# Cross-attention block on one core: the setup reordered with q ahead of k, gathers split by batch, and the first pair's shift added to the scores by a second product

### Which function is being tuned?

```python
xq = layer_norm(x, qn_w, qn_b)
ctx = layer_norm(context, cn_w, cn_b)
q = (xq @ q_w).reshape(B, N, H, D)
kv = (ctx @ kv_w).reshape(B, M, 2, H, D)
k, v = (kv[:, :, 0], kv[:, :, 1])
attn = jnp.einsum('bnhd,bmhd->bhnm', q, k) * scale
attn = jnp.where(xa_mask[:, None, :, :], neg, attn)
attn = jax.nn.softmax(attn, axis=-1)
out = jnp.einsum('bhnm,bmhd->bnhd', attn, v).reshape(B, N, C)
x = x + out @ proj_w + proj_b
h = layer_norm(x, n2_w, n2_b)
h = jax.nn.gelu(h @ fc1_w + fc1_b, approximate=False) @ fc2_w + fc2_b
return x + h
```

### What does the change do?

In the setup, x and the q weights are loaded first, and q is projected ahead of k and v; the small vectors come in one transfer. For the first pair, q's high parts are stored first, and the gathers into QR and QM are done for the first batch and then for the second, in halves of the columns. The shift of the first pair is transposed to 17 rows in SBUF for each batch (`first_shift`) and added by a second product with a matrix `pick` of 17 rows that selects a head's row, accumulated onto the score product. GpSimd copies this pair's mask into QM. In the first pair's body the second pair's transposes, k and q projections come behind later score products than before. Weights of the MLP are split partly in the loop's first pair.

```diff
+        FIRST_RB = (A[2], A[3], F[1])
+        FIRST_VP = A[0]
+        FIRST_SHT = F[0]
...
             load_ctx(0)
-            load_xa(0)
-            for dst, src in ((raw_kv, kv_w), (raw_q, q_w)):
-                sp.dma_start(dst[:], src.rearrange("(k p) n -> p k n", p=P)).then_inc(qkv_loaded, 16)
             load_mask(0)
-            for dst, src in ((raw_w1, fc1_w), (raw_w2, fc2_w)):
-                sp.dma_start(dst[:], src.rearrange("(k p) n -> p k n", p=P)).then_inc(mlp_loaded, 16)
-            for qq in range(2):
-                for i in range(4):
-                    rows = slice(32 * i + 16 * qq, 32 * i + 16 * qq + 16)
-                    sp.dma_start(raw_p[rows], proj_w.rearrange("(q g i d) c -> q i d g c", q=2, g=G, i=4)[qq, i]).then_inc(pw_loaded, 16)
+            sp.dma_start(raw_w1[:], fc1_w.rearrange("(k p) n -> p k n", p=P)).then_inc(fc1_w_loaded, 16)
+            sp.dma_start(raw_w2[:], fc2_w.rearrange("(k p) n -> p k n", p=P)).then_inc(fc2_w_loaded, 16)
+            sp.dma_start(raw_p[:], proj_w).then_inc(pw_loaded, 16)
+            load_xa(1)
             load_ctx(1)
-            load_xa(1)
-            store_k(0)
-            store_q(0, 0)
-            store_q(0, 1)
-            gather_q_for_maxima(0)
-            gather_k_for_scores(sp, 0)
-            gather_q_for_scores(0)
+            store_q_high(0, 0)
+            store_q_high(0, 1)
+            gather_q_for_maxima(0, slice(0, N), first_loaded)
+            store_q_low(0, 0)
+            store_q_low(0, 1)
+            gather_k_for_maxima(sp, 0, first_loaded)
+            gather_q_for_scores(0, slice(0, N), first_qm_loaded)
+            gather_q_for_maxima(0, slice(N, TN), qr_loaded)
+            gather_q_for_scores(0, slice(N, TN), qm_loaded)
...
+            def pick_rows():
+
+                pool.memset(pick[:].bitcast(F32), 0.0).then_inc(pick_done, 1)
+                pool.wait_ge(pick_done, 1)
+                pool.affine_select(out=pick[:, :, 0:M], in_=pick[:, :, 0:M].bitcast(F32),
+                                   compare_op=ALU.not_equal, fill=1.0, base=0,
+                                   pattern=[[-1, H], [0, M]], channel_multiplier=1).then_inc(pick_done, 1)
+                pool.affine_select(out=pick[:, :, M:MX], in_=pick[:, :, M:MX].bitcast(F32),
+                                   compare_op=ALU.not_equal, fill=-BIG, base=-H,
+                                   pattern=[[0, H], [0, 1]], channel_multiplier=1).then_inc(pick_done, 1)
+
+            def first_mask_for_scores(b):
+                pool.wait_ge(mask_loaded, 16)
+                toks = slice(b * N, (b + 1) * N)
+                for n in range(2):
+                    heads = slice(n * (H // 2), (n + 1) * (H // 2))
+                    pool.tensor_copy(QM[0:M, heads, toks], mask_u8[:, b].unsqueeze(1).to_broadcast([M, H // 2, N])).then_inc(mask_qk, 1)
...
             rstd_x(0)
+            first_mask_for_scores(0)
+            first_mask_for_scores(1)
+            pick_rows()
...
+            def first_shift_rows(b):
+                if b == 0:
+                    act.wait_ge(first_shift_mm, 1)
+                else:
+                    act.wait_ge(shiftT_mm, 1)
+                act.activation(first_shift[:, b * N:(b + 1) * N], FIRST_SHT[0:H + 1, b * N:(b + 1) * N],
+                               ACT.Copy).then_inc(first_shift_done, 1)
+
+            act.dma_start(vec_rows[:], vectors).then_inc(vecs_loaded, 16)
+            act.dma_start(raw_kv[:], kv_w.rearrange("(k p) n -> p k n", p=P)).then_inc(kv_w_loaded, 16)
...
+            act.wait_ge(vecs_done, 2)
+            weight_high(qw_hi, raw_q, q_w_loaded, 0, q_w_hi_done)
+            weight_high(kvw_hi, raw_kv, kv_w_loaded, 2, kv_w_hi_done)
...
+            act.wait_ge(q_bias_done, 1)
+            q_high(0, 0)
+            mlp_weight_high(1)
+            q_high(0, 1)
+            act.wait_ge(kv_bias_done, 1)
             k_high(0)
-            q_high(0, 0)
-            q_high(0, 1)
-            act.wait_ge(pat_done, 2)
-            gather_k_for_maxima(act, 0)
+            act.wait_ge(k_hi_done, G)
+            store_k_part(act, 0, k_hi, k_hi_stored)
             proj_weight_high()
-            for n in range(8):
+            act.wait_ge(k_lo_done, G)
+            store_k_part(act, 1, k_lo, k_lo_stored)
+            mlp_weight_high(2)
+            mlp_weight_high(3)
+            act.wait_ge(pat_done, 1)
+            gather_k_for_scores(act, 0, first_qm_loaded)
+            for n in range(4, 8):
                 mlp_weight_high(n)
-            mask_for_scores(0)
-            shift_rows(0)
-            spread_shift(act, 0)
+            first_shift_rows(0)
...
-                    if prep and p == 3:
+                    if not mlp and p == 3:
+                        first_shift_rows(1)
+                    if prep and p == (3 if mlp else 6):
                         k_high(j + 1)
-                    if prep and p == 5:
+                    if prep and p == (5 if mlp else 9):
                         q_high(j + 1, 0)
-                    if prep and p == 9:
+                    if prep and p == (9 if mlp else 11):
...
+            def first_shifts(b, done):
+                ts = slice(b * TB, (b + 1) * TB)
+                dve.wait_ge(max_done, RBANKS // 2 * (b + 1))
+                dve.tensor_scalar(shift[:, H, ts], shift[:, 0, ts], GONE, None, ALU.is_gt).then_inc(done, 1)
+                dve.wait_ge(done, 1)
+                dve.tensor_scalar(shift[:, 0:H, ts], shift[:, 0:H, ts], FLOOR, -1.0, ALU.max, ALU.mult).then_inc(done, 1)
...
+            q_low(0, 0)
+            fc1_weight_low(0)
+            q_low(0, 1)
             k_low(0)
-            dve.tensor_copy(KR[:].rearrange("p h b m -> p (h b) m"), pat_r[0:RROWS].to_broadcast([RROWS, H * NB, MX])).then_inc(pat_done, 1)
-            q_low(0, 0)
-            q_low(0, 1)
-            dve.wait_ge(bias_mm, 2)
-            dve.tensor_copy(bv[:], ST[0][0:MX, 0:C]).then_inc(setup_done, 1)
-            dve.wait_ge(setup_done, QKV_READY)
-            v_values(0)
+            dve.wait_ge(bv_mm, 1)
+            dve.tensor_copy(bv[:], ST[0][0:MX, 0:C]).then_inc(bv_done, 1)
+            dve.wait_ge(bv_done, 1)
+            v_values(0, FIRST_VP)
+            fc1_weight_low(1)
             ln_stats(1)
             ln_moments(1)
             proj_weight_low()
-            for n in range(4):
-                mlp_weight_low(n)
             fc1_bias_evacuate()
-            for r in range(RBANKS):
-                row_max(0, r)
-            shifts(0)
+            for r in range(RBANKS // 2):
+                row_max(0, r, FIRST_RB)
+            first_shifts(0, first_max_shift)
+            for r in range(RBANKS // 2, RBANKS):
+                row_max(0, r, FIRST_RB)
+            first_shifts(1, shift_done)
             normalise_ctx(1)
             normalise_x(1)
+            fc1_weight_low(2)
...
+                if first is not None:
+                    if r == 0:
+                        pe.wait_ge(first_loaded, FIRST_LOADS)
+                        pe.wait_ge(mask_max, 1)
+                    if r == RBANKS // 2:
+                        pe.wait_ge(qr_loaded, FIRST_QR_LOADS)
+                    if r >= 3:
+                        pe.wait_ge(max_done, r - 2)
...
+            def first_shift_transposes(b):
+
+                if b == 0:
+                    pe.wait_ge(first_max_shift, 2)
+                else:
+                    pe.wait_ge(shift_done, 2)
+                for t in range(b * TB, (b + 1) * TB):
+                    last = pe.transpose(FIRST_SHT[0:H + 1, t * P:(t + 1) * P], shift[:, :, t], ident[:])
+                last.then_inc(first_shift_mm if b == 0 else shiftT_mm, 1)
...
+            def first_scores(p):
+
+                b, hp = divmod(p, H // 2)
+                if p == 0:
+                    pe.wait_ge(pick_done, 3)
+                    pe.wait_ge(first_qm_loaded, 6 * 16)
+                if p == H // 2:
+                    pe.wait_ge(qm_loaded, FIRST_QM_LOADS)
+                if hp == 0:
+                    pe.wait_ge(mask_qk, 2 * (b + 1))
+                    pe.wait_ge(first_shift_done, b + 1)
+                if p >= 2:
+                    pe.wait_ge(exp_done, p - 1)
+                for i in range(2):
+                    h = 2 * hp + i
+                    dst = ST[p % 2][0:MX, i * N:(i + 1) * N]
+                    pe.matmul(dst, KM[0:SHIFT, h, b], QM[0:SHIFT, h, b * N:(b + 1) * N], start=True, stop=False)
+                    last = pe.matmul(dst, pick[:, h], first_shift[:, b * N:(b + 1) * N], start=False, stop=True)
...
-            cT(0)
-            xT(0, 1)
-            xT(0, 0)
-            pe.wait_ge(cT_lo_done, 1)
-            pe.wait_ge(setup_done, 2 + 1)
-            k_proj(0)
-            pe.wait_ge(setup_done, 2 + 1 + 2)
-            q_proj(0, 0)
-            q_proj(0, 1)
             pe.wait_ge(bv_in_done, KC)
             for k in range(KC):
                 last = pe.matmul(ST[0][0:MX, 0:C], bv_in[:, k], raw_kv[:, k, C:],
```

(234 more changed lines are left out.)

259 lines of the change are left out of this document (127 added, 132 removed).

### Where does the old version spend its time?

One profiled execution on the slowest core, in us unless ns is written; L12 is line 12 of the kernel. 1 busy time (PEld: TensorE's weight loads), 2 busy tenths in 40 slices (PEclk: granted clock), 3 DMA queues, 4 the chain that ended last, 5 costly groups with the idle time before them and its releaser, 6 DMA issues.

```text
span 793.9 us, 17013 instructions
## 1 busy us (share of the span) xinstructions
PE 758.0 (95%) x5615; PEld 638.2 (80%) x5615; DVE 602.3 (76%) x1379; ACT 562.2 (71%) x781; POOL 181.2 (23%) x185
## 2 busy tenths in 40 slices
PE   6748899999999999999999999999999999999998
PEld 6636779788787978888797978879797887879687
DVE  5737787888787878878887878878778887868453
ACT  4608677887777777786777778677777778777732
POOL 3312214130321314031131412122141303112130
PEclk9759899999999999999999999999999999999999
DMA  7766749485675939476594948667493957749100
GB/s 243 152 101 156 87 142 137 128 139 125 148 107 159 141 116 142 112 153 115 150 124 139 132 114 154 111 154 111 149 148 116 140 120 147 108 122 134 32 28 26
DMA packets 89479, 100.47 MB, mean 127 GB/s; under 512 B 9061, under 2 KB 63577, under 8 KB 89433
## 3 DMA queue, kind: packets, MB, share of 16 engines
q1 hardware_dynamic: 88694, 99.55, 64.8%
q10 hardware_dynamic: 754, 0.53, 0.3%
HBM read 69.22 MB, written 30.83 MB: 126 GB/s over the span
## 4 chain that ended last, share of the span: by engine, by line
PE 46%; issue 22%; DVE 12%; DMA 10%; POOL 3%; ACT 3%; SPq 2%; POOLq 0%; DVEq 0%; ACTq 0%
PE A L865 13%; PE F L865 10%; PE A L944 4%; PE ST L935 4%; DMA xin<-in_x 4%; DVE shift L665 3%; DMA sd<-cT_lo 3%; PE ST L917 2%; PE A L960 2%; PE F L989 2%; DVE o_tok L713 2%; PE F L991 2%; PE F L990 2%; DMA QR<-qd 1%; DVE xT_hi L637 1%
## 5 line engine op out<-in xcount | busy, mean ns | idle before, releaser
L507 ACT ACTIVATE probs<-ST 78x512 f32<-78x512 f32 x256 | 137.5, 587 | 61.4 <-PE ST L935 59.1
L989 PE MATMUL F<-w_hi,g_hi 128*128 128x256 f32 x480 | 138.5, 288 | 0.0
L991 PE MATMUL F<-w_hi,g_lo 128*128 128x256 f32 x480 | 133.8, 279 | 0.0
L990 PE MATMUL F<-w_lo,g_hi 128*128 128x256 f32 x480 | 133.8, 279 | 0.0
L527 ACT ACTIVATE QM<-mask_u 77x2048 fp32r<-77x2048 uint8 x64 | 116.9, 1897 | 0.0
L593 DVE TENSOR_TENSOR g_lo<-g_f,g_hi 128x512 fp32r<-128x512 f32 x128 | 88.3, 690 | 32.8 <-ACT g_hi L541 30.0
L424 POOL TENSOR_TENSOR xin<-xin,projb 128x1024 f32<-128x1024 f32 x16 | 38.1, 2384 | 319.8 <-DVE g_lo L593 288.8
L935 PE MATMUL ST<-QM,KM 127*78 127x256 f32 x512 | 94.1, 295 | 3.9 <-ACT probs L507 2.0
L989 PEld LDWEIGHTS F<-w_hi,g_hi 128*128 128x128 f32 x480 | 90.3, 188 | 6.2 <-issue 6.2
L990 PEld LDWEIGHTS F<-w_lo,g_hi 128*128 128x128 f32 x480 | 90.5, 189 | 0.0
L935 PEld LDWEIGHTS ST<-QM,KM 127*78 127x78 f32 x512 | 58.6, 146 | 39.3 <-ACT probs L507 27.0
(11 more groups left out here) (168 smaller groups left out, 1864.5 us busy)
## 6 DMA issues: line engine op xcount, KB each, us to landing
QM<-qd SPq DMA_DIRECT2D x48, 512.0 KB, 14.4
xa<-in_x SPq DMA_DIRECT2D x16, 512.0 KB, 4.0
qd<-q_hi SPq DMA_DIRECT2D x32, 256.0 KB, 2.1
qd<-q_lo SPq DMA_DIRECT2D x32, 256.0 KB, 2.0
xin<-in_x SPq DMA_DIRECT2D x16, 512.0 KB, 5.1
QR<-qd SPq DMA_DIRECT2D x16, 480.0 KB, 5.2
out<-xin SPq DMA_DIRECT2D x30, 256.0 KB, 6.8
KM<-kd SPq DMA_DIRECT2D x48, 156.0 KB, 6.9
```

The source lines that it names most:

```text
L507: act.activation(probs[:, quad % NSLOT, 2 * (p % 2):2 * (p % 2) + 2], ST[p % 2][0:MX].rearrange("p (h n) -> p h n", n=N), ACT.Exp, scale=S ...
L989: pe.matmul(dst, g_hi[:, k, tok], w2_hi[:, k], start=(k == 0), stop=False)
L990: pe.matmul(dst, g_hi[:, k, tok], w2_lo[:, k], start=False, stop=False)
L991: last = pe.matmul(dst, g_lo[:, k, tok], w2_hi[:, k], start=False, stop=(k == HC - 1))
```

### What were the times without the change?

| | us |
|---|---|
| median of 3 executions (lowest, highest) | 793.02 (792.24, 795.12) |
| the profiled execution's own time | 795.71 |
| its span in the profile | 793.9 |
| PE busy / DVE busy / ACT busy / POOL busy | 758.0 / 602.3 / 562.2 / 181.2 |
| first maxima start on PE | 35.22 |
| first scores of the first pair, in the chain of waits | 58.40 |
| last q projection of the second pair ends | 66.3 |
| its maxima start | 78.11 |
| first product of the second pair's body | 103.58 |

### What was predicted before the run?

Before about 104 us the kernel was taken to wait on transfers. First scores 15.4 us earlier, less 6 for later second-pair maxima and 1 for a cooler clock, gave 8.4 us: 784.5 us, 777 to 791 in 8 cases of 10.

### What happened to the run time?

Slower: a run takes 3.4% more time than it did.

| | before | after |
|---|---|---|
| median, us | 794.07 (4 runs, 792.24 to 795.21) | 820.57 (4 runs, 818.96 to 822.18) |
| span of the profiled execution, us | 793.9 | 817.1 |
| granted TensorE clock over the span | 0.979 | 0.956 |

The ratio after to before is 1.0343, with a 95% interval of 1.0316 to 1.0369: the change makes the kernel 3.4% slower, by some 26.5 us. Ratios in this document are worked out from fast runs alone (one execution with both edits, of 802.66 us, was slow), so they can differ a little from the quotient of two medians.

A forecast was written before the change was run, and what follows sets the result against it.

The forecast's parts named there:

- The step that failed first: First pair's scores: 32 extra products of about 0.12 us cost up to 3.5 us, with TensorE nearly full.
- everything added to the first pair's body: Extra products, second pair's transposes and three groups of maxima make the second pair's maxima some 6 us later after first scores.
- a cooler clock: At the first pair's scores, a cooler TensorE clock costs about 1 us more.
- The strongest way to a slower kernel: Half-length gathers as slow as whole, late GpSimd masks, second pair's q chain waiting: start gains 6, loses 8; slower 0.04.
- The second step that failed: First scores start at about 43 us, 15.4 us earlier, without the DRAM trip and eight idle products.
- q was to be stored 5 us earlier: In the setup, q is stored some 5 us earlier, ahead of the gathers that the first scores need.
- The gather of the second batch's q: Before the first scores: second batch's half of QR, issued behind the first batch's QM, lands near 42 us.
- The trip through DRAM: Ahead of the first scores, the wait for the shift's store to DRAM, 8.75 us in the chain, goes.
- part of the gain was to be given back: Of 15.4 us won at the first scores, 6 and 1 us are lost again, leaving 8.4 us.
- The second pair's last q projection: In the first pair's body, it moves from 8 us behind the first scores to some 14.

The follow-up runs named there:

- both edits: The changed kernel with the second product's operands zero-filled to 128 rows and the first pair's mask copied by ScalarE: 794.02 us, ratio 0.9983.

### Why was the prediction wrong?

The prediction was 784.5 us, faster by 1%. Measured were 820.57 us beside 794.07 before, 3.4% slower (1.0316 to 1.0369).

**The main cause: score products of 125 rows alternating with products of 17 rows.** In the first pair's scores each product took 0.27 us from start to start at the full clock and 0.43 at the half clock; between products of 125 to 128 rows it is 0.12 and 0.21. The granted clock stood at 0.50 of full speed (1.2 of 2.4 GHz) from 56 to 84 us while TensorE showed as busy throughout. The stretch with the scores and attention of the first pair took 40.2 us instead of 14.9. With zero rows added to the second product's operands, to 128 in all, the products came every 0.12 us, the clock was 1.00 from 60 us on, the stretch took 23.7 us and the kernel 799.9 us. So 16.5 of the 25.3 us that the stretch grew by are the alternation's, in pace and clock together; the other 8.8 stay with the rows filled. To 64 rows the pace stayed at 0.27 us and the stretch took 40.3.

The clock's part shows in two more comparisons. With eight warm-up products put ahead of the scores, and the rows not filled, the clock was at 1.00 from 60 to 64 us and fell back to 0.50; that kernel took 819.4 us. And with the mask copied by ScalarE, the kernel with 17 rows began its scores at the full clock and was at 0.50 from 56 to 76 us (816.3 us), where the same kernel with 128 rows began them at the half clock and was at 1.00 from 56 us on (794.0 us). What in the alternation brings the clock down is not shown.

That the two heights lose what lies between 0.12 and 0.27 us because the next weight load isn't hidden is an inference: the load takes 0.14 us in the rows, and 0.12 and 0.14 make 0.26; at the half clock it takes 0.20 to 0.22 us, which with 0.21 makes 0.41 to 0.43 beside the 0.43 measured. The Trainium skill, TensorEngine Tiling (Array Packing), Key Properties, says that a change of tiling mode drains TensorE; the row modes it lists are of 128, 64 and 32 rows. If products of 17, 64 and 125 rows run in three such modes, which no run here shows, then 17 and 64 rows cost a drain beside 125 and 128 do not, and the three paces would agree with it. The Trainium skill, TensorE: Matmul & The Clock Gate, LDWEIGHTS (loading the stationary operand), says that a weight load takes its time from the columns and not the rows; the loads agree (0.139 us at 17 rows, 0.144 at 125, both of 78 columns), but the pace of the products doesn't follow from the single load.

**The step that failed first.** The prediction priced the second products at 32 times 0.12 us, up to 3.5 us (the product is 3.8), taking 0.12 from products that all had 127 rows. In its sum this price doesn't stand by itself: there are 6 us for everything added to the first pair's body, and 1 us for a cooler clock, for which it gave no source. But the neighbours of 125 rows slowed too: 64 products and not 32, 0.15 us each or about 9.6 us at the full clock, and the clock stayed low for some 28 us. Filling the rows gave back 20.7 us. The strongest way to a slower kernel that was named, 795 us through late masks and slow short gathers, had part of the second cause but not this one.

**The second step that failed: the start.** Forecast were first scores at 43 us, measured 55.27. Three things lie in it.
- GpSimd's copies of the mask stand beside VectorE's normalising, which took 7.65 us for four operations where it had taken 1.37. With ScalarE doing the copies the scores started at 49.67 and the kernel took 816.3 us; with the rows filled in both, the same step took it from 799.9 to 794.0 us. The prediction named late masks as a risk, but not that the copies slow another engine. The Trainium skill, SBUF — State Buffer, SBUF: two separate sides, says that VectorE and GpSimd share a pair of ports, and that a GpSimd operation, or a VectorE operation in a two-port mode, holds the pair to its end while the other waits. That each normalising lasted as long as one copy (1.96 to 1.98 beside 1.88 to 1.95 us) agrees with it.
- q was to be stored 5 us earlier. ScalarE began the second of q's high parts at 24.63 before and at 29.41 after, 4.8 us later; with the mask on ScalarE at 22.91, which is 1.7 earlier and not 5. And the first maxima started at 45.03 instead of 35.22, released by the gather of k, which now comes after q: even with the mask on ScalarE they started at 38.74.
- The gather of the second batch's q for the maxima was named as what comes last ahead of the scores, and it was: 9.27 us in the chain. With both causes mended (the rows filled to 128, the mask copied by ScalarE), and the maxima that need it moved behind the first scores, these came a further 5.2 us earlier, at 44.40.

**What was right, and a third size that was off.** The trip through DRAM left the chain, and part of the gain was to be given back in the first pair's body. The second pair's last q projection was to end some 14 us behind the first scores instead of 8, and its maxima to come 6 us later by that. With both causes mended it ended 18.8 us behind them (68.35 and 49.55), where before it had been 8.2 (66.32 and 58.16). Of these 10.6 us the starts in the timeline give 5.7 to the score products (48 with their second products ahead of it instead of 16, a third of them at the half clock), 2.4 to the maxima and transposes that moved there, 1.0 to a block of attention, and 1.5 to a wait for the second batch's shift. The way on to the maxima was 1.8 us shorter, so they started 28.8 us behind the first scores (78.33) instead of 20.0 (78.11): 8.8 us, and the 8.6 us of the earlier start were gone there. That kernel took 794.0 us beside 793.6, ratio 0.9983 (0.9953 to 1.0014). So without the two causes the change would still have brought nothing that can be measured, and 784.5 was too low by this as well. A start a further 5.2 us earlier changed nothing either (793.9 us).

### What carries over to other kernels?

Don't price a small product by its own columns alone: here products of 17 or of 64 rows between products of 125 slowed both, and filling the missing rows with zeros up to 128 brought 0.27 us per product back to 0.12. Heights between 64 and 125 were not measured. If TensorE's row in the profile is full while the count of products per stretch drops and the granted clock is at half, the engine is not at its peak: compare starts of products before and after. And a wait that is taken off the start of a pipeline is only worth what the next pair's chain lets through; look where that chain begins before counting the gain.

### What did the runs show of the hardware that was not expected?

- Products of 256 columns, 0.12 us from start to start when all are of 125 to 128 rows, take 0.27 us when every other one has 17 or 64 rows, and 0.43 us against 0.21 at the half clock.
- In the kernel with the warm-up the granted clock fell from 1.00 to 0.50 at 64 us while TensorE's row showed no idle time; in the changed kernel it stayed at 0.50 through the second pair's k projection too (from 74.56 to 77.20), whose products are all of 128 rows.
- With the mask copied by ScalarE, the first pair's scores with 17 rows took the clock from 1.00 to 0.50, and with 128 rows, from nearly the same start, it went from 0.50 to 1.00.
- Four VectorE operations that took 1.37 us together (0.34 us each on average) took 1.96 to 1.98 us each beside GpSimd copies of 1.88 to 1.95 us.
